# Two score passes of neighbouring images in one round of eight steps, with interleaved key and query stacks

## The chip, the cores and the metric

The kernel runs on one core of a Trainium2 chip. The metric is the device time of one execution in microseconds (us), lower is better. Five engines work in parallel, each through its own queue in order: TensorE (PE, matmuls; PEld is its weight load), VectorE (DVE), ScalarE (ACT), GpSimd (POOL) and SyncE (SP, which here issues the transfers of the image stage). They are tied together by semaphores that the kernel waits on by hand. Matmul results land in PSUM, everything else lives in SBUF.

## The reference, cut to what matters

Sixteen images of 256x256 go through a Haar wavelet reweighting, then through a block with two attentions and a mixture of experts. The part that the change touches is the second one, softmax attention with 16 heads of width 16 over the 256 rows of an image:

```python
hh = _layernorm(h2, ln1_g, ln1_b)          # 256 rows x 256 columns, one image
q, k, v = hh @ Wq, hh @ Wk, hh @ Wv        # 16 heads of width 16
p = softmax(q k^T / sqrt(16))              # 16 heads x 256 x 256
x4 = x3 + (p v) @ Wo
m  = layernorm(x4, ln2_g, ln2_b)           # then router, top-2 of 8 experts
```

The lines stand for the reference's code, cut to names and shapes. Ahead of it, each image passes a small "splat" attention with 16 centres (distances, exponentials, sums, states, output), which gives `h2`. After it, `m` goes to the router, and the experts (8, hidden width 1024) run over sorted tiles of 256 rows, last of all.

## The kernel before, in words

There are five stages: the wavelets (until about 130 us of the profile), the image stage (until 812.7 us), the routing, the experts, and the sum of the expert outputs. The change lies in the image stage, which handles one image after another; the stages behind it start when the last image's router logits are there.

A softmax row needs its maximum first. The kernel computes the scores of an image twice. The **first pass** (`first_scores`, L1613) puts the scores of two heads, 128x1024 values, into one half of the PSUM tensor `big`, and DVE takes the row maxima of them (`maxima`, L1167 to L1172). Eight such sets make an image. Then DVE splits the negated maxima into two f16 parts (`maximum_parts`), PE turns them (L1635), ACT copies them out (L865), and SP sends them by two transfers (L457) as extra rows into the query stack. The **second pass** (`second_scores`, L1623) computes the scores again with these rows, in transposed form and with the maximum already subtracted, and ACT takes the exponentials (`probabilities`, L873). PE then multiplies by the values (`context`, L1651) and projects the output (L1660).

To keep f32 accuracy in f16 matmuls, queries and keys are kept as a high and a low part, stacked on partitions: `kst` and `qst` hold for each of two row groups 16 rows of one part, then 16 rows of the next. SP builds the stacks by 12 transfers for each image (L436).

The order of the work is written out by hand, as one list for each engine and round (`image_round`). Round i runs on PE: output of the splat attention for image i+1, values of image i, the eight first-pass sets of image i with the projections for image i+1 between them, the turned maxima, then the eight second-pass sets of image i with the context matmuls between them. Both passes use the two halves of `big` in turn. Rounds -3 to 3 and 12 to 17 are written out; rounds 4 to 11 are a loop of two rounds.

## Time and profile before

| what | value |
|---|---|
| median of 3 runs | 1365.49 us (1364.27 to 1365.74) |
| profiled execution, time | 1362.12 us |
| profiled execution, span | 1360.4 us |
| PE busy | 1025.7 us, 75% |
| DVE busy | 695.9 us, 51% |
| ACT busy | 466.4 us, 34% |
| POOL busy | 588.9 us, 43% |
| mean granted TensorE clock | 0.829 of full |

The profiled execution's time is 1.7 us above its span: 1.7 us lie around what the profile sees. Busy shares are means over all stages; the expert stage (about 860 to 1340 us) has PE at 90% and more in most slices of the page, the image stage 60% to 80%. The granted clock is the share of 2.4 GHz at which the matmul array ran; 0.50 is its lower level, 1.2 GHz.

### The profile page before, as it was taken

How to read it: one execution, taken by the hardware profiler on the slowest of the kernel's cores; microseconds unless marked ns; L12 is line 12 of the kernel's file. 1: busy time of each engine (PE TensorE's matmuls, PEld its weight loads, DVE VectorE, ACT ScalarE, POOL GpSimd, SP SyncE). 2: the span in 40 equal slices, each digit the busy share in tenths (PEclk: the TensorE clock that was granted, in tenths of full speed). 3: DMA queues.
4: the chain of work that ended last, by engine and by line, in shares of the span. 5: the costliest groups of instructions: out<-in, count | busy, mean ns of one | idle time of the engine just before them, and what ended most of it. 6: DMA issues, size and time to landing. Idle time of an engine off the chain costs nothing.

```text
span 1360.4 us, 26122 instructions
## 1 busy us (share of the span) xinstructions
PE 1025.7 (75%) x7883; PEld 741.6 (55%) x7884; DVE 695.9 (51%) x1719; ACT 466.4 (34%) x912; POOL 588.9 (43%) x673
## 2 busy tenths in 40 slices
PE   5586677688767778777776641499999999999950
PEld 4454434444444444444443321388888899988840
DVE  3962245655554565554555538434444444444427
ACT  2243243344444344444343320233333333333300
POOL 4155100544433544433444473345555555555420
PEclk8798677788787788787788765599999999999975
DMA  7000102112222211121221221022222222222129
GB/s 202 1 1 0 39 25 71 58 54 67 73 74 67 78 48 59 64 78 62 78 79 47 78 76 11 16 65 74 70 69 69 73 66 73 69 73 69 39 67 327
DMA packets 85311, 92.15 MB, mean 68 GB/s; under 512 B 18929, under 2 KB 77585, under 8 KB 85137
## 3 DMA queue, kind: packets, MB, share of 16 engines
q1 hardware_dynamic: 74560, 68.48, 15.8%
q0 software_dynamic: 8400, 22.32, 5.2%
q10 hardware_dynamic: 2304, 0.78, 0.3%
q8 instruction: 23, 0.38, 0.1%
q14 instruction: 24, 0.19, 0.0%
HBM read 51.70 MB, written 27.00 MB: 58 GB/s over the span
## 4 chain that ended last, share of the span: by engine, by line
PE 59%; DVE 13%; SPq 7%; issue 6%; ACT 5%; DMA 4%; POOL 3%; ACTq 1%; DVEq 0%; POOLq 0%
PE acc L1792 15%; PE big L1782 15%; SPq L436 5%; PE big L1609 5%; PE acc L1651 5%; PE py L1660 4%; PE acc L1586 3%; DMA work<-work 2%; PE px L1562 2%; DVE work L1170 2%; PE px L1570 2%; DVE work L1193 2%; ACT expert_w L873 1%; PE py L1676 1%; ACT work L848 1%
## 5 line engine op out<-in xcount | busy, mean ns | idle before, releaser
L1792 PE MATMUL acc<-expert_w,work 128*128 x1872 | 213.6, 275 | 4.9 <-DVE work L1377 4.9
L957 ACT ACTIVATE work<-big,work 128x256 f32<-128x256 f32 x312 | 122.1, 475 | 276.2 <-DVE work L1377 236.8
L1782 PE MATMUL big<-work,expert_w 128*128 128x256 f16 x1872 | 214.1, 275 | 2.9 <-ACT work L950 2.9
L1782 PEld LDWEIGHTS big<-work,expert_w 128*128 x1872 | 184.6, 99 | 26.3 <-issue 3.4
L1792 PEld LDWEIGHTS acc<-expert_w,work 128*128 128x128 f16 x1872 | 182.9, 99 | 26.9 <-issue 5.2
L1170 DVE TENSOR_REDUCE work<-big 128x4 f32<-128x1024 f32 x128 | 151.7, 1220 | 68.1 <-PE big L1609 67.8
L1609 PE MATMUL big<-work 50*128 50x256 f16 (+1 forms) x1024 | 113.1, 333 | 79.0 <-DVE work L1170 44.9
L1388 DVE SCALAR_TENSOR_TENSOR work<-acc,work 128x256 f32<-128x256 f32 x78 | 29.5, 419 | 193.0 <-PE acc L1792 193.0
L1609 PEld LDWEIGHTS big<-work 50*128 50x128 f16 (+1 forms) x1024 | 39.6, 106 | 161.1 <-DVE work L1170 66.0
L690 POOL DMA_INDIRECT y_rows<-work,sidx x78 | 99.6, 1277 | 47.5 <-POOL sidx L687 33.9
L1190 DVE STREAM_TRANSPOSE work<-acc 128x512 f32<-128x512 f32 x32 | 22.9, 717 | 156.6 <-PE acc L1651 156.6
L1377 DVE TENSOR_TENSOR work<-work 128x1024 bf16<-128x1024 f32 x78 | 97.8, 1254 | 2.7
L683 POOL DMA_INDIRECT work<-m_rows,gidx x78 | 77.2, 990 | 45.4 <-POOL gidx L680 33.5
L623 POOL TENSOR_TENSOR work<-work,g2b 128x512 f32<-128x512 f32 x16 | 20.2, 1264 | 157.4 <-ACT work L811 157.4
L873 ACT ACTIVATE work<-big 128x1024 f32<-128x1024 f32 x64 | 64.9, 1021 | 46.7 <-PE big L1609 46.4
L873 ACT ACTIVATE expert_w<-big 128x1024 f32<-128x1024 f32 x64 | 63.3, 1019 | 43.2 <-PE big L1609 42.1
L1586 PE MATMUL acc<-work,mats 128*128 128x256 f32 x256 | 67.9, 412 | 12.4 <-ACT work L848 12.4
L645 POOL TENSOR_TENSOR expert_w<-work,expert_w 128x1024 bf16<-128x1024 f32 (+1 forms) x32 | 68.2, 2133 | 10.2 <-POOL expert_w L640 10.2
L664 POOL TENSOR_SCALAR expert_w<-expert_w 128x256 f32<-128x256 f32 (+1 forms) x64 | 42.9, 691 | 65.7 <-DVE expert_w L1087 65.7
L1586 PEld LDWEIGHTS acc<-work,mats 128*128 128x128 f32 x256 | 49.1, 202 | 26.8 <-ACT work L848 17.4
L636 POOL TENSOR_TENSOR work<-work,wscale 128x1024 f32<-128x1024 f32 x32 | 60.6, 1893 | 0.0
L1660 PE MATMUL py<-mats,work 128*128 128x256 f32 x128 | 56.7, 589 | 3.3 <-DVE work L1196 3.3
(312 smaller groups left out, 1637.2 us busy)
## 6 DMA issues: line engine op xcount, KB each, us to landing
work<-in_L_ffn_W SPq DMA_DIRECT2D x32, 512.0 KB, 4.4
work<-expert_w SPq DMA_DIRECT2D x192, 64.0 KB, 2.6
work<-y_rows SPq DMA_DIRECT2D x32, 256.0 KB, 4.1
h_rows<-work SPq DMA_DIRECT2D x16, 256.0 KB, 2.2
x_rows<-expert_w SPq DMA_DIRECT2D x16, 256.0 KB, 2.3
m_rows<-work SPq DMA_DIRECT2D x16, 256.0 KB, 2.2
mats<-h_rows SPq DMA_DIRECT2D x32, 128.0 KB, 2.2
expert_w<-in_x SPq DMA_DIRECT2D x3, 1024.0 KB, 21.5
```

The source lines that it names most:

```text
L645: g.tensor_tensor(lo[:, part_], raw, hi[:, part_], ALU.subtract).then_inc(w_lo.sem, 1)
L683: g.indirect_dma_start(xg[:, t, :], None, m_dram, bass.IndirectOffsetOnAxis(ap=gidx[:, t:t + 1], axis=0)).then_inc(x_in.sem, 16)
L690: g.indirect_dma_start(y_dram, bass.IndirectOffsetOnAxis(ap=sidx[:, t:t + 1], axis=0), ys[:, t, :], None).then_inc(y_out.sem, 16)
L873: s.activation(probs[u % 4].rearrange("p r c q -> p (r c q)"), big[:, u % 2, :], ACT.Exp, scale=float(DH) ** -0.5).then_inc(exp_done.sem, 1)
L957: last = s.activation(hf[:, f, :], big[:, half, k * TT:(k + 1) * TT], ACT.Gelu_apprx_tanh, bias=b1e[:, bass.ds(e * FC + f, 1)], scale=1.0 ...
L1170: v.tensor_reduce(mx[:, :, :, u].rearrange("p c r -> p r c"), big[:, u % 2, :].rearrange("p (r c k) -> p r c k", r=2, c=NS), AX.X, ALU.max ...
L1377: v.tensor_tensor(h_lo[:, sl], hf[:, sl], h_hi[:, sl], ALU.subtract).then_inc(split_done.sem, 1)
L1586: last = t_.matmul(acc[:, where + o, :], w[:, c, o * P:(o + 1) * P], hhT[:, c, :], start=(c == 0), stop=(c == NC - 1))
L1609: last = t_.matmul(dst[:, r * 512 + c * 256:r * 512 + (c + 1) * 256], x[par][rows, s, c * P:(c + 1) * P], y[par][rows, s, :], start=True, ...
L1660: last = t_.matmul(py[:, t * 256:(t + 1) * 256], ctxn[:, k, t * P:(t + 1) * P], wop[:, k, :], start=(k == 0), stop=(k == 1))
L1782: last = t_.matmul(dst, w[:, bass.ds(e * (NC * F) + (c * F + f * P), P)], x[:, c, :], start=(n == 0 and c == 0), stop=(n == 2 and c == NC ...
L1792: last = t_.matmul(acc[:, 2 * t, :], x[:, f, t * P:(t + 1) * P], w[:, bass.ds(e * (FC * D) + f * D, D)], start=(f == 0 and n == 0), stop=( ...
```

## The change

One round now runs the **second** pass of image i and the **first** pass of image i+1 together, in eight steps. In step s PE issues the first-pass set s of image i+1 into half 0 of `big`, then the second-pass set s of image i into half 1, then some of the other work. DVE takes all maxima from half 0, ACT all exponentials from half 1. All rounds are written out (-5 to 18), and the first three stand between the last images of the wavelet stage.

What goes with it: queries go to `py`, keys to the upper half of `acc`; `hhT`, `qst` and `kst` have three copies; the stacks interleave their parts (row 4d+b instead of 16b+d), so that one transfer fills 32 rows of both row groups, and an image needs 6 of them and one of 4 rows that clears the maximum rows; the maxima go out in two halves of four sets each; the stacks are cleared by six fills and three additions on DVE at the start, where four fills stood; the expert weights are loaded and split in four pieces of 512 columns instead of two of 1024; every engine's list is written anew. The matmul sizes and their number are the same, except that the score matmuls contract over 64 rows of each group instead of 48 or 50.

```diff
-        def first_scores(i, par, s):
-            if s == 0:
-                k_in.wait(pe, i, 6)
-                q_in.wait(pe, i, 6)
-            if s < 2:
-                exp_done.prior(pe, i, 7 + s)
-            else:
-                max_done.wait(pe, i, s - 1)
-            s_written.sig(scores(big[:, s % 2, :], par, s, qst, kst, 3 * DH))
...
+        def first_scores(i, s):
+            if s == 0:
+                k_in.wait(pe, i, 3)
+                q_in.wait(pe, i, 4)
+                max_done.prior(pe, i, 8)
+            else:
+                max_done.wait(pe, i, s)
+            s_written.sig(scores(big[:, 0, :], s, qst[i % 3], kst[i % 3]))
+
+        def second_scores(i, s):
+            if s % 4 == 0:
+                neg_in.wait(pe, i, s // 4 + 1)
+            if s == 0:
+                exp_done.prior(pe, i, 8)
+            else:
+                exp_done.wait(pe, i, s)
+            p_written.sig(scores(big[:, 1, :], s, kst[i % 3], qst[i % 3]))
+
+        def maximum_rows(i, half):
+            negm_ready.wait(pe, i, half + 1)
+            if half == 0:
+                if is_image(i + 1):
+                    hhT_ready.wait(pe, i + 1, 1)
...
+            elif is_image(i + 2):
+                h2_ready.wait(pe, i + 2, 1)
...
+        def image_round(i):
+            n1, n2, n3, n4, c1, c2, c3 = i + 1, i + 2, i + 3, i + 4, i - 1, i - 2, i - 3
+            for s in range(8):
+                if is_image(n1):
+                    first_scores(n1, s)
+                if is_image(i):
+                    second_scores(i, s)
+                if s == 0:
+                    if is_image(i):
+                        maximum_rows(i, 1)
+                    if is_image(c3):
+                        router_logits(c3)
+                if s == 1:
+                    if is_image(c1):
+                        context(c1, 3)
+                    if is_image(n3):
+                        splat_sums(n3)
+                if s == 2:
+                    if is_image(i):
+                        values(i)
+                    if is_image(n3):
+                        splat_states(n3)
+                if s == 3:
+                    if is_image(i):
+                        context(i, 0)
+                    if is_image(c1):
+                        output_projection(c1, 0)
+                    if is_image(n2):
+                        attention_input(n2)
+                if s == 4:
+                    if is_image(c1):
+                        output_projection(c1, 1)
+                    if is_image(n2):
+                        project_k(n2)
+                    if is_image(n1):
+                        maximum_rows(n1, 0)
+                if s == 5:
+                    if is_image(n2):
+                        project_q(n2)
+                    if is_image(n4):
+                        front_turned(n4)
+                    if is_image(i):
+                        context(i, 1)
+                if s == 6:
+                    if is_image(n4):
+                        splat_products(n4)
+                if s == 7:
+                    if is_image(i):
+                        context(i, 2)
+                    if is_image(c2):
+                        router_tokens(c2)
+                    if is_image(n3):
+                        splat_output(n3)
```

The list of DVE, and the stacks on SP:

```diff
+        def image_round(i):
+            n1, n2, n3, n4, n5, c1 = i + 1, i + 2, i + 3, i + 4, i + 5, i - 1
+            if is_image(n2):
+                splat_residual(n2)
+            if is_image(n1):
+                maximum(n1, 0)
+            if is_image(n3):
+                affinities(n3)
+            if is_image(n1):
+                maximum(n1, 1)
+            if is_image(c1):
+                context(c1, 1)
...
+            if is_image(n1):
+                maximum(n1, 6)
+            if is_image(n4):
+                distances(n4)
+            if is_image(i):
                 context(i, 0)
+            if is_image(n1):
+                maximum(n1, 7)
+                maximum_parts(n1, 1)
+            if is_image(n5):
+                front_stats(n5)
...
+        def stack(dst, b, src, landed):
+
+            sp.dma_start(dst[b::4].rearrange("p s q -> p (s q)"), src).then_inc(landed.sem, 16)
```

On PE, a written-out round before reads as follows, from the first-pass sets to the second-pass sets (`big<-work` are scores of either pass, x4 is one set; `acc<-work,mats` are the projections, `px<-ident` and `py<-ident` turned inputs, `big<-ident` the turned maxima):

```order
L1609 MATMUL big<-work 128x256 x12
L1660 MATMUL py<-mats,work 128x256 x2
...
L1609 MATMUL big<-work 128x256 x4
L1586 MATMUL acc<-work,mats 128x256 x4
L1609 MATMUL big<-work 128x256 x4
L1586 MATMUL acc<-work,mats 128x256 x4
L1609 MATMUL big<-work 128x256 x4
L1543 MATMUL px<-ident,work 128x128 x4
L1635 MATMUL big<-ident,work 32x128 x2
L1555 MATMUL px<-cT,work 128x16 x4
L1543 MATMUL py<-ident,work 128x128 x4
L1609 MATMUL big<-work 128x256 x8
```

The first-pass sets come singly here with a projection between them, and the turned maxima stand between the two passes. In a round of the change, from step 1 to step 4, PE's queue reads (`big<-work` x8 is now one set of each pass, first pass ahead; L1714 is the context, L1604 and L1606 the splat sums, L1655 the values, L1612 the splat states, L1726 the output projection):

```order
L1662 MATMUL big<-work 128x256 x8
L1714 MATMUL acc<-expert_w,work 32x256 x8
L1604 MATMUL px<-work,expert_w 128x16 x4
L1606 MATMUL px<-ident,work 16x128 x2
L1662 MATMUL big<-work 128x256 x8
L1655 MATMUL py<-mats,work 128x256 x4
L1612 MATMUL px<-mats,work 16x256 x2
L1662 MATMUL big<-work 128x256 x8
L1714 MATMUL acc<-work 32x256 x8
L1726 MATMUL py<-mats,work 128x256 x2
L1581 MATMUL px<-ident,expert_w 128x128 x4
L1662 MATMUL big<-work 128x256 x8
```

Between any two first-pass sets there is now a second-pass set and some other matmul of the round, in every step.

On DVE, a round before takes the eight maxima in one block, just behind the splat residual and its statistics (L1149 to L1157):

```order
L1149 TENSOR_TENSOR work<-expert_w,px 128x512
L1112 BN_STATS work<-work 128x6 x2
L1115 BN_AGGR work<-work 128x2 x2
L1155 TENSOR_SCALAR work<-work 128x2 x2
L1156 TENSOR_SCALAR work<-work 128x2
L1157 TENSOR_SCALAR work<-work 128x2
L1170 TENSOR_REDUCE work<-big 128x2x2 x8
L1177 CAST work<-work 128x4x8
```

In the change the round's boundary on DVE, from the last maximum of one image to the first of the next, reads (L1202 are the maxima, L1211 and L1212 the split, L1144 to L1157 the statistics of a later image, L1182 to L1190 the splat residual):

```order
L1202 TENSOR_REDUCE work<-big 128x2x2
L1211 CAST work<-work 128x4x4
L1212 TENSOR_TENSOR work<-work 128x4x4
L1144 BN_STATS work<-expert_w 128x6 x2
L1147 BN_AGGR work<-work 128x2 x2
L1156 TENSOR_SCALAR work<-work 128x2
L1157 TENSOR_SCALAR work<-work 128x2
L1182 TENSOR_TENSOR expert_w<-expert_w,px 128x512
L1144 BN_STATS work<-work 128x6 x2
...
L1202 TENSOR_REDUCE work<-big 128x2x2
```

The maxima no longer stand together: other work of the round lies between most of them, and two blocks of it lie between the last of one image and the first of the next.

## Rows read from the trace of the kernel before

**Rows 1.** Windows: length, busy us (instructions) by engine, granted clock, DMA share, GB/s.

```profile
542.31:582.67 40.36, 30.31 (x209) 17.47 (x209) 22.10 (x52) 16.98 (x29) 17.66 (x18) 0.79 0.20 65
```

**Rows 2.** Timeline of ACT: start, us; one copy of the turned maxima per image.

```profile
186.23 0.36 ACT L865 COPY work<-big 32x256 f16<-32x256 f16 x1 [0.88 <-PE big L1635]
222.71 0.36 ACT L865 COPY work<-big 32x256 f16<-32x256 f16 x1 [0.88 <-PE big L1635]
...
301.95 0.36 ACT L865 COPY work<-big 32x256 f16<-32x256 f16 x1 [1.10 <-PE big L1635]
...
623.18 0.36 ACT L865 COPY work<-big 32x256 f16<-32x256 f16 x1 [0.87 <-PE big L1635]
...
740.67 0.36 ACT L865 COPY work<-big 32x256 f16<-32x256 f16 x1 [1.79 <-PE big L1635]
773.29 0.36 ACT L865 COPY work<-big 32x256 f16<-32x256 f16 x1 [13.73 <-PE big L1635]
```

**Rows 3.** Timeline of DVE, the first instruction of the routing: start, us.

```profile
812.69 1.10 DVE L1274 CAST work<-work 128x128 f32<-128x128 int32 x1 [14.26 <-ACTq L934]
```

**Rows 4.** The chain of waits in image 9's round: start, us, what.

```profile
538.36 0.62 SPq L436
...
543.64 0.73 SPq L457
...
544.43 1.99 DMA work<-work
```

**Rows 5.** Waits in four rounds (502.27 to 662.59): total us, times, longest.

```profile
PE big L1609 <- DVE work L1170: 12.6, 4, 3.2
```

**Rows 6.** The chain of waits, PE work at the full clock (one row at the low).

```profile
689.90 1.06 PE py L1660 x4
...
692.67 0.60 PE px L1543 x4
...
694.37 2.01 PE acc L1586 x8
...
711.12 1.86 PE acc L1651 x16
...
715.14 0.32 PE big L1609 x4
715.46 1.00 PE acc L1651 x16
```

**Rows 7.** Timeline of PE: start, us; values, splat products.

```profile
523.58 2.00 PE L1602 MATMUL py<-mats,work 128*128 128x256 f32 x8
...
542.21 1.07 PE L1555 MATMUL px<-cT,work 128*128 128x16 f32 x8
```

**Rows 8.** Windows around single blocks of DVE (residual, context, split, distances, statistics).

```profile
525.74:528.01 2.27, 0.38 (x8) 0.09 (x2) 1.93 (x10) 0.46 (x1) 1.41 (x2) 1.00 0.00 0
518.16:520.18 2.02, 2.02 (x28) 1.56 (x32) 1.91 (x5) 0.82 (x3) 0.00 (x0) 1.00 0.00 0
541.53:541.93 0.40, 0.00 (x0) 0.00 (x0) 0.37 (x3) 0.00 (x0) 0.00 (x0) 1.00 0.48 164
543.64:544.28 0.64, 0.41 (x3) 0.44 (x4) 0.57 (x5) 0.00 (x0) 0.00 (x0) 0.88 0.30 102
549.12:550.55 1.43, 1.31 (x7) 1.31 (x7) 1.24 (x7) 0.13 (x1) 0.00 (x0) 0.50 0.54 183
```

**Rows 9.** The maxima in those four rounds, grouped by line: busy us, mean ns.

```profile
L1170 DVE TENSOR_REDUCE work<-big 128x4 f32<-128x1024 f32 x32 | 38.2, 1222 | 18.6 <-PE big L1609 18.5
```

**Rows 10.** Windows by granted clock, columns as in Rows 1.

```profile
544.10:549.24 5.14, 1.68 (x13) 0.68 (x11) 2.12 (x12) 2.63 (x4) 0.89 (x2) 0.50 0.20 67
549.24:554.40 5.16, 5.16 (x36) 2.94 (x38) 1.12 (x6) 2.26 (x5) 1.23 (x4) 0.50 0.75 253
...
609.00:615.40 6.40, 6.40 (x26) 3.38 (x24) 4.22 (x4) 1.09 (x2) 5.88 (x4) 0.50 0.07 25
```

**Rows 11.** Groups by shape, DVE, whole span: the fill of the key stacks.

```profile
L1045 DVE MEMSET work<- 32x2048 f16 x4 | 7.1, 1765 | 1.9 <-issue 1.4 <-DVE mats L1041 0.5
```

More of the change, by code:

```diff
@@ new lines, in stacks @@
+        def stacks(i):
+            k, q = kst[i % 3], qst[i % 3]
+            p_written.prior(sp, i, 8, back=3)
+            neg_in.prior(sp, i, 2, back=3)
+            sp.dma_start(q[3::32].rearrange("p s q -> p (s q)"), k[7::32].rearrange("p s q -> p (s q)")).then_inc(q_in.sem, 16)
+            k_hi.wait(sp, i, 1)
+            stack(k, 0, qk_hi[:, 512:1024], k_in)
+            stack(k, 2, qk_hi[:, 512:1024], k_in)
+            k_lo.wait(sp, i, 1)
+            stack(k, 1, qk_lo[:, 512:1024], k_in)
+            q_hi.wait(sp, i, 1)
+            stack(q, 0, qk_hi[:, 0:512], q_in)
+            stack(q, 1, qk_hi[:, 0:512], q_in)
+            q_lo.wait(sp, i, 1)
+            stack(q, 2, qk_lo[:, 0:512], q_in)
@@ L479, in _ @@
+        for i in range(FIRST_ROUND, LAST_ROUND + 1):
+            image_round(i)
         for c in (*c_in, y_free, res_in):
@@ L927, in image_round @@
                 probabilities(i, 6)
+            if is_image(c1):
+                expert_tokens(c1)
+            if is_image(i):
                 probabilities(i, 7)
-            if c_:
-                expert_tokens(i - 1)
-        run_rounds(act, image_round)
+            if is_image(n4):
+                affinities(n4)
+        for kind, n in DWT_REST:
+            if kind == "in":
+                column_in(n)
+                coefs_in(n - 1)
+            elif kind == "last":
+                coefs_in(n)
+            elif kind == "logits":
+                band_exps(n)
+            elif kind == "out":
+                rows_half(n)
+                rows_whole(n)
+            elif kind == "round":
+                image_round(n)
@@ L933, in _ @@
+        for i in LATER_ROUNDS:
+            image_round(i)
         logit_read.wait(act, B - 1, 1)
@@ L1527, in _ @@
         last.then_inc(prep_pe, 1)
-        for kind, n in DWT_REST:
-            if kind == "in":
-                columns(n)
-                coefs(n - 1)
-            elif kind == "last":
-                coefs(n)
-            elif kind == "logits":
-                logits(n)
-            elif kind == "out":
-                rows_back(n)
         def turned(dst, src):
@@ L1741, in _ @@
+        for kind, n in DWT_REST:
+            if kind == "in":
+                columns(n)
+                coefs(n - 1)
+            elif kind == "last":
+                coefs(n)
+            elif kind == "logits":
+                logits(n)
+            elif kind == "out":
+                rows_back(n)
+            elif kind == "round":
+                image_round(n)
+        for i in LATER_ROUNDS:
+            image_round(i)
         logit_psum.wait(pe, B - 1, 1)
```

560 lines of the change are left out of this document (256 added, 304 removed).

## The prediction

> **What bounds the kernel now.** I read the windows first, then the times at which each image's turned maxima come out, then the chain of waits in one round, then the waits themselves.
>
> The image stage is one round per image. The copies of the turned maxima stand one round apart: the eight rounds of the loop take (623.18 - 301.95)/8 = 40.15 us each, five full written-out rounds (79.24 + 117.49)/5 = 39.35 us [rows 2]. In such a round PE is busy for 30.3 of 40.4 us at a granted clock of 0.79, DVE for 22.1, ACT for 17.0, POOL for 17.7 [rows 1]. No engine is full: the round is a chain. PE stands still in two places. In the first pass only two sets fit into `big`, so a set waits for a maximum, 12.6 us in four rounds, 3.2 at the longest [rows 5], because the maxima stand behind DVE's other blocks. Between the passes, the maxima must travel from DVE over PE, ACT and SP. SP has eight stack transfers of the next image ahead of them, from 538.36 to 543.64, 5.3 us; the maxima go at 543.64 and land at 546.42 [rows 4]. These gaps cost twice: PE is busy for only 1.68 of 5.14 us in such a stretch and falls to the lower clock, and it stays there for another 5.16 us in which it is busy throughout; elsewhere a low stretch of solid work lasts 6.40 us [rows 10].
>
> **What the change removes.** The maxima go out in halves. The first half leaves in step 4 or 5 and is needed at the next round's step 0; the second leaves at step 0 and is needed in step 4. Both have about 10 us for the 2.8 us that the trip from SP takes [rows 4]. Every maximum has another set's work on PE beside it. So both waits named above go, if the new order does not make others.
>
> **The new round, laid end to end.** The loop that closes on itself is this. DVE's last maximum of an image is followed by the split (0.40), the statistics of a later image (1.43) and the splat residual (2.27), then the first maximum of the next image (1.22): 5.3 us [rows 8, 9]. Only then can PE issue the second first-pass set, and from there to the end of step 6 PE has solid work. At the full clock: 12 sets at 0.32, 3.9; three contexts at 1.00, 3.0; two halves of the output projection at 1.06, 2.1; two projections at 2.01, 4.0 [rows 6]; values 2.0 [rows 7]; two turned inputs at 0.60, 1.2 [rows 6]; splat products 1.07 [rows 7], states taken the same, sums one and a half of it, 3.7 together; turned maxima 0.3, an estimate. That is 20.2 us. Inside it DVE has 22.1 - 9.2 = 12.9 us of work [rows 1] and keeps up. After step 6 DVE still does the distances (0.64), a context block (2.02) and the last maximum (1.22), 3.9 us [rows 8, 9]. Sum: 5.3 + 20.2 + 3.9 = 29.4 us.
>
> Three things come on top.
>
> The clock. In the 5.3 us of the boundary PE has little but one set of each pass, the turned maxima and the router logits, some 2 us, as busy as in the stretch at 544 us in which the clock fell [rows 10]. It should fall here too, and come back 5.2 to 6.4 us after solid work resumes. At the low level a context takes 1.86 against 1.00 [rows 6], so about half of that time is lost: 2.6 to 3.2, I take 2.9. Bounds: 0 if it never falls; 5.2 if a whole low stretch like the one from 544.10 to 554.40, 10.3 us, lies in solid work [rows 10].
>
> Hand-overs. One costs some 0.06 (543.64 + 0.73 to 544.43) [rows 4]; a dozen are on the loop, 0.7. In steps 6 and 7 PE and DVE arrive together by this sum, so each small lateness counts: 1.5 more. 2.2 together is an estimate, bounds 0 and 4.
>
> The score matmuls contract over 64 rows instead of 48 or 50. No row shows 64; a context, which contracts over 128, is paced by its columns as well, so I take nothing. If time went with rows, 64/50 on 12 sets is 1.1 us.
>
> So a round takes 29.4 + 2.9 + 2.2 = 34.5 us, bounds 31.0 (clock up, 1.6 of hand-overs) and 38.2 (5.2 and 3.6).
>
> **What must stay hidden.** The query stack is the last thing that the next round's step 0 needs. After the query projection in step 5 come ACT's copy, two transfers, and one with the low part: three issues at 0.66 (5.3/8) and a flight of 2.0 [rows 4], 4.6 us with 0.6 for the copy. Till the round ends PE still has a turned input 0.6, a context 1.0, a set of each pass 0.64 and the products 1.07, and then DVE's 3.9, together 7.2. Cover 2.6 us; a transfer over 32 rows of twice the size is not in the trace, and up to a flight twice as long it costs nothing. Beyond, each us late is a us per round, for PE's queue stands still at that set with the second pass behind it. SP's queue also holds the weight loads ahead of the maxima; they wait for POOL, whose 17.7 us of work [rows 1] fit into 34.5. The clearing transfer and the third copies wait for nothing late.
>
> **The start.** Four fills of 32x2048, 7.1 us and 1.9 between them [rows 11], become six of half the length (128x1024 in the order of instructions) and three additions of 128x2048. A fill with its wait took 9.0/4 = 2.25; at half of that six make 6.7; an addition has no row, between 0.7 (some two thirds of such a fill's 1.1) and 2.2 each. So -0.2 to +4.3 against 9.0. The first rounds stand between the last wavelet images, which shortens image 0's splat chain and delays these images. I set both together to nothing, bounds -6 and +6.
>
> **The sum.** Image 0's first pass is over at 186.23, image 15's at 773.29, and the routing begins at 812.69 [rows 2, 3], 39.40 later; that tail keeps its steps and I leave it. The rounds at both ends lack work: before, the first took 36.48 and the last 32.62 against 39.35 [rows 2], 9.6 less together; with more rounds short of some image I take 12. Then 186.2 + 15 x 34.5 - 12 + 39.4 = 731.1 against 812.7: 81.6 us less. The profiled execution took 1362.12; the median of the runs is 3.4 above it. 1362.1 - 81.6 + 3.4 = 1284.
>
> **The rivals.**
>
> *The clock holds or hardly falls.* The router logits and the sets might be enough. A round of 30 to 32.5: 1217 to 1254 us. Against it: as thin a stretch fell before [rows 10]. 0.15.
>
> *More waits than laid out.* PE's steps are short, and each begins with a set that waits for the maximum before; every step can have a small gap, and the clock swings more than once a round. A round of 36.5 to 39: 1314 to 1351. The Trainium skill has this as a rule (TensorE: Matmul & The Clock Gate, "A second HAM failure mode: psum-queue depth-cycling"): a PE that idles briefly between groups of matmuls, again and again, swings between its two clocks and loses throughput. By that rule this change invites it; the rows show falls after long gaps only. 0.20.
>
> *The interleaving gains nothing.* DVE's order, with blocks of 2 us between maxima, could hold PE as long as the old waits did. What is left is the loop that goes, 0.8 us [rows 2] in eight rounds, 6 us: 1359. By the skill (Runtime: NRT & Kernel Launch, "Instruction fetch mechanics") a taken branch breaks the sequential fetch, which written-out code avoids; the trace agrees with its 0.8 us. 0.04, half of it within 0.2%.
>
> *Slower.* The clock stays low in the whole 20.2 us of solid work: 20.2 x 1.86 = 37.6, a round of 49, 15 x 49 - 12 = 723 against 587.1: 1501 us. It decides from a round of (587.1 + 12)/15 = 39.9 on, that is 11 us more at the low clock than I take. Late query stacks would pay into the same account. 0.06.
>
> **The numbers.** The forecast case, a round of 32.5 to 36.5, 1254 to 1314 us, has 0.55. A measurement of this kernel tells about 0.2%, 2.7 us, from no change. Faster: 0.55 + 0.15 + 0.20 + 0.02 = 0.92; same 0.02; slower 0.06. The range goes from a round of 31.0 (1231) to one of 38.2 (1340) and holds the forecast case, two thirds of the first rival and three quarters of the second: 0.80.
>
> **What would show it.** In the profile after: a round, read from two neighbouring last maxima, of 33 to 36 us; DVE's maxima released by PE's sets at most for tenths of a us; PE waiting for DVE once a round, ahead of the second first-pass set, 1 to 2 us; one low-clock stretch per round behind it, mean clock 0.85 to 0.9; no wait of PE for stack or maximum transfers; the routing's first instruction near 731 us, and nothing changed behind it. Wrong would be: a second wait in mid-round, a wait for the query stack in step 0, or a clock near 1 or near 0.5 throughout.

## The result and the profile after

The changed kernel takes 1245.34 us (median of 4 runs, 1233.61 to 1248.59) against 1365.32 for the kernel before (4 runs): a ratio of 0.911, 95% interval 0.904 to 0.917, 8.9% faster. The forecast was 1284 us, with a range of 1230 to 1340. The profiled execution took 1242.64 us, its span is 1240.7. Run five times more beside the experiments below, the same kernel took 1234.72 us, ratio 0.905 (0.902 to 0.908). The experiments are compared with that run, by their ratios.

The page of the changed kernel, part 1 (busy time, share of the span, instructions):

```profile
PE 1004.5 (81%) x7915; PEld 758.1 (61%) x7916; DVE 726.6 (59%) x1757; ACT 469.1 (38%) x928; POOL 606.8 (49%) x769
```

PE does nearly the same work (7915 instructions, 7883 before) in less span; its busy time falls by 21 us, most likely because less of it runs at the low clock. The image stage is where the time went. The windows of the changed kernel, from one image's second copy of turned maxima to the next image's (columns as in [rows 1]), and the rest of the program from the last copy on:

```profile
194.93:223.74 28.81, 23.21 (x174) 14.38 (x174) 17.71 (x42) 15.52 (x27) 2.43 (x7) 0.80 0.12 38
...
351.98:383.78 31.80, 28.28 (x211) 18.44 (x211) 24.39 (x54) 17.14 (x31) 18.71 (x25) 0.82 0.26 84
383.78:416.68 32.90, 29.82 (x211) 18.92 (x211) 24.37 (x54) 17.14 (x31) 18.70 (x25) 0.76 0.25 82
...
479.84:509.20 29.36, 25.85 (x211) 16.93 (x211) 25.16 (x54) 17.14 (x30) 18.60 (x25) 0.90 0.28 92
...
572.58:599.33 26.75, 24.33 (x199) 15.12 (x200) 23.49 (x45) 15.56 (x27) 17.47 (x20) 0.91 0.30 100
599.33:626.25 26.92, 20.71 (x181) 12.37 (x181) 22.46 (x40) 14.74 (x24) 19.38 (x22) 0.92 0.31 100
626.25:649.69 23.44, 17.37 (x157) 9.81 (x157) 17.75 (x29) 11.02 (x16) 16.19 (x19) 0.86 0.20 65
649.69:694.46 44.77, 28.01 (x176) 17.58 (x176) 12.12 (x29) 13.21 (x21) 37.25 (x42) 0.65 0.24 79
694.46:1240.70 546.24, 445.43 (x4126) 395.85 (x4126) 265.52 (x421) 149.49 (x361) 256.85 (x284) 0.89 0.26 79
```

The first window begins at 194.93, where [rows 2] had image 0 at 186.23. The eleven rounds from 223.74 to 572.58 take 348.84/11 = 31.7 us each, against 39.35 to 40.15 before. The clock differs from round to round, 0.76 to 0.90, and the length with it. The stretch behind the last copy is 44.77 us (39.40 before), and what follows it has not changed: 546.24 against 547.7. The first instruction of the routing stands at 694.46 instead of 812.69 [rows 3]: 118.2 of the 119.5 us between the two profiled executions.

The chain of waits in the round from 383.78 on (start, us, what):

```profile
384.71 1.14 DVE work L1202
385.84 0.05 issue
385.89 1.04 PE big L1662 x8
386.92 1.86 PE acc L1714 x16
...
392.00 3.71 PE py L1655 x8
395.71 1.50 PE px L1612 x4
397.21 0.54 PE big L1662 x8
397.75 1.00 PE acc L1714 x16
...
408.06 1.23 DVE work L1202
...
409.79 1.06 DVE work L1166
410.86 0.64 DVE work L1223
...
412.70 1.20 DVE work L1202
413.90 0.02 issue
...
417.61 1.14 DVE work L1202
418.74 0.05 issue
418.79 1.03 PE big L1662 x8
```

This is the loop that the prediction laid end to end: the first maximum releases PE's second first-pass set at 385.89; PE works without a pause until the first-pass set of step 6 at 408.06, at half speed until 397.2 (a context at 1.86, values at 3.71) and at full speed behind it (a context at 1.00); then DVE's tail until 413.90; then DVE's boundary until 418.74. 22.17 + 5.84 + 4.84 + 0.05 = 32.90, the whole round.

The waits of PE in four rounds (319.24 to 448.54: total us, times, longest), all that the list names for PE's matmuls, with the maxima's own wait ahead of them:

```profile
DVE work L1202 <- PE big L1662: 22.1, 12, 4.2
...
PE big L1662 <- DVE work L1202: 7.1, 8, 1.4
...
PE px L1696 <- DVE expert_w L1182: 5.6, 4, 1.6
```

PE waits for DVE three times a round, all at the boundary: 1.44 us for the last maximum, 1.2 to 1.6 for the splat residual's addition, which frees `px` for the turned maxima, and 0.34 for the first maximum; 3.2 us together. No wait for a stack or a maximum transfer is in the list. DVE's waits for PE, up to 4.2 us, lie in mid-round, the longest where PE runs at the low clock; they cost nothing, since PE is the one on the path there.

### The profile page after: what moved, and what is told of

The parts are those of the page before. It is cut to its first block, busy times and chain, and to the rows that moved or that the text cites. A ratio compares the mean times of both kernels' runs of the same rounds, so it can differ in the third digit from the quotient of the medians.

```text
span 1240.7 us, 25497 instructions
## 1 busy us (share of the span) xinstructions
PE 1004.5 (81%) x7915; PEld 758.1 (61%) x7916; DVE 726.6 (59%) x1757; ACT 469.1 (38%) x928; POOL 606.8 (49%) x769
## 4 chain that ended last, share of the span: by engine, by line
PE 68%; DVE 19%; issue 4%; DMA 2%; POOL 2%; ACT 2%; ACTq 1%; SPq 0%; DVEq 0%; POOLq 0%
PE acc L1867 17%; PE big L1857 17%; PE big L1662 5%; PE acc L1714 5%; DVE work L1202 5%; PE py L1655 4%; PE py L1726 3%; PE acc L1636 3%; PE py L1636 3%; PE px L1604 2%; DVE work L1144 2%; PE px L1612 2%; PE acc L1549 1%; DMA work<-y_rows 1%; PE acc L1544 1%
## 5 line engine op out<-in xcount | busy, mean ns | idle before, releaser
L1202 DVE TENSOR_REDUCE work<-big 128x4 f32<-128x1024 f32 x128 | 155.5, 1215 | 73.4 <-PE big L1662 73.3
L1662 PE MATMUL big<-work 64*128 64x256 f16 x1024 | 94.7, 309 | 47.7 <-DVE work L1202 41.9
L1662 PEld LDWEIGHTS big<-work 64*128 64x128 f16 x1024 | 43.8, 102 | 92.3 <-issue 50.1
L598 POOL TENSOR_TENSOR work<-work,halfneg 128x2 f32<-128x2 f32 x16 | 11.2, 700 | 137.2 <-DVE work L1157 137.2
L650 POOL TENSOR_TENSOR expert_w<-work,expert_w 128x512 bf16<-128x512 f32 x64 | 74.4, 1162 | 5.1
L634 POOL TENSOR_TENSOR work<-work,wscale 128x512 f32<-128x512 f32 x64 | 67.7, 1057 | 0.0
L614 POOL TENSOR_TENSOR work<-work,halfneg 128x2 f32<-128x2 f32 x16 | 11.3, 706 | 102.4 <-DVE work L1249 102.4
L808 ACT ACTIVATE expert_w<-expert_w,work 128x256 f32<-128x256 f32 x96 | 52.2, 592 | 12.9 <-POOL work L610 12.9
L1424 DVE CAST work<-work 128x1024 f16<-128x1024 f32 x78 | 57.1, 732 | 0.0
L1431 DVE COPY work<-py 128x512 bf16<-128x512 bf16 x39 | 16.6, 425 | 57.9 <-PE py L1844 57.9
```

Source lines behind the costliest of these rows:

```text
L634: g.tensor_tensor(raw, raw, wscale[:].broadcast_to([P, 512]), ALU.mult).then_inc(w_hi.sem, 1)
L650: g.tensor_tensor(lo[:, part_], raw, hi[:, part_], ALU.subtract).then_inc(w_lo.sem, 1)
L1202: v.tensor_reduce(mx[:, :, :, u].rearrange("p c r -> p r c"), big[:, 0, :].rearrange("p (r c k) -> p r c k", r=2, c=NS), AX.X, ALU.max, ne ...
L1662: last = t_.matmul(dst[:, r * 512 + c * 256:r * 512 + (c + 1) * 256], x[rows, s, c * P:(c + 1) * P], y[rows, s, :], start=True, stop=True)
```

## The experiments

The theory: a round is the loop above, with DVE's boundary (4.9), PE's solid work (17.0 at the full clock), DVE's tail (5.8), and 2 to 5 us lost because PE's idle time at the boundary brings the clock down. The rivals are named with each run. Times are medians; ratios are to the kernel before, run beside each of them.

**E1: fill PE's idle time.** `filler(n)` issues n matmuls 128x256 in f32 that nobody reads, into a part of `acc` that is free at the boundary.

```diff
+                full = s == 0 and is_image(n1) and is_image(c1)
+                if full:
+                    half_ready.wait(pe, c1, 1)
+                    filler(4)
                 if is_image(n1):
                     first_scores(n1, s)
                 if is_image(i):
                     second_scores(i, s)
+                if full:
+                    filler(6)
...
+                if full:
+                    filler(4)
```

> The changed kernel, with 14 matmuls more per round that nobody reads: 4 ahead of the first set, 6 behind the two sets of step 0, 4 behind the router logits, all into a part of acc that is free there, so that PE hardly idles at the round's boundary. Theory (the round is a loop of DVE's boundary 4.9 us, PE's solid work 17.0 at the full clock, DVE's tail 5.8, and 4 to 5 lost to the low clock that starts in the boundary's idle time): the clock stays up, a round falls from 31.9 to 27.5 to 29 us, some 1190 us in all (1180 to 1210). Rival 1 (the clock falls for a reason other than this idle time): same clock of 0.76 to 0.83 per round, 1240 to 1250. Rival 2 (the fillers delay the sets behind them): up to 1 us more per round, 1250 to 1260.

1230.6 us, ratio 0.904 (0.901 to 0.906). A round in the windows:

```profile
401.46:431.63 30.17, 29.83 (x239) 20.40 (x239) 23.80 (x54) 17.03 (x30) 18.79 (x25) 1.00 0.27 90
```

The clock is 1.00 in all full rounds, with nothing changed but PE's idle time: the fall is due to this idle time. The theory's time, 1180 to 1210 us, was missed, and the gain over the changed kernel is not clear of noise, because the fill was too much: one f32 matmul of the source is two instructions of the trace, 28 a round that take 6.6 us together, and PE, busy for 29.8 of 30.17 us, became the bound itself. PE's own work is 29.8 - 6.6 = 23.2 us at the full clock, against 26 to 30 in the full rounds above.

What the low clock costs can be read from the same instructions in both kernels, from the second first-pass set to the fourth (here E1, then the changed kernel, whose second set stands at 385.89 above):

```profile
404.18 0.61 PE L1662 MATMUL big<-work 64*128 64x256 f16 x8
...
410.38 0.61 PE L1662 MATMUL big<-work 64*128 64x256 f16 x8
```

```profile
397.14 0.61 PE L1662 MATMUL big<-work 64*128 64x256 f16 x8
```

They take 6.20 us at the full clock and 11.25 in the round shown, 5.05 more. Without this loss that round would take 32.90 - 5.05 = 27.85 us. A round of the changed kernel with a shorter low stretch gives the same length:

```profile
481.95 1.04 PE L1662 MATMUL big<-work 64*128 64x256 f16 x8 [0.34 <-DVE work L1202]
...
489.77 0.61 PE L1662 MATMUL big<-work 64*128 64x256 f16 x8
...
511.41 1.04 PE L1662 MATMUL big<-work 64*128 64x256 f16 x8 [0.69 <-DVE work L1202]
```

It lasts 29.46 us and loses 7.82 - 6.20 = 1.62, which leaves 27.84.

**E5: half the fill** (1, 4 and 2 matmuls).

```diff
-                    filler(4)
+                    filler(1)
...
-                    filler(6)
+                    filler(4)
...
-                    filler(4)
+                    filler(2)
```

> As the kernel with fillers, but 7 instead of 14 per round (1 ahead of the first set, 4 behind the two sets of step 0, 2 behind the router logits): some 3.3 us of PE a round instead of 6.7 at the full clock. With 14 the clock stayed at 1.00, PE was busy 29.8 of 30.17 us and so was the bound itself. Theory: the clock still stays up, PE needs 23.2 + 3.3 = 26.5 us and no longer binds, and the round is the loop without its clock loss, 4.9 + 17.0 + 5.9 = 27.8 us; 2.4 us a round less than with 14, 1196 to 1204 us. Rival 1 (the thinner filling lets the clock fall): rounds of 29.5 to 32, 1220 to 1245. Rival 2 (a round of 30.2 is set by something other than PE): 1228 to 1233.

1213.2 us, ratio 0.889 (0.886 to 0.892).

```profile
277.43:308.23 30.80, 28.64 (x225) 18.87 (x225) 27.30 (x61) 17.00 (x30) 19.69 (x26) 0.94 0.27 88
308.23:335.96 27.73, 26.88 (x225) 17.81 (x225) 23.62 (x47) 17.02 (x30) 17.75 (x24) 1.00 0.29 96
335.96:365.12 29.16, 27.01 (x225) 17.79 (x225) 25.72 (x54) 17.00 (x30) 18.72 (x25) 1.00 0.28 92
```

This fits none of the expected ranges. The clock is 1.00 in most full rounds; in two of eleven it falls to the low level for 3.4 us (0.94 in the window). The windows of 30.80 and 27.73 us are not rounds of two lengths: the copy that bounds them stands late at 308.23, so that seven of DVE's instructions fall into the window before (x61 and x47 for x54). From one last maximum to the next, that round takes 29.37 us, and ten of the eleven full rounds take 29.15 to 29.37:

```profile
302.48 1.19 DVE L1202 TENSOR_REDUCE work<-big 128x4 f32<-128x1024 f32 x1
...
331.85 1.19 DVE L1202 TENSOR_REDUCE work<-big 128x4 f32<-128x1024 f32 x1
```

So these rounds take 1.3 us more than the 27.85 of the loop without clock loss. At the full clock PE comes to the fourth first-pass set before DVE has taken the third maximum, and waits for it (DVE, then PE, in the round from 394.28 on):

```profile
399.79 2.32 DVE L1226 TENSOR_TENSOR work<-work 128x128 f32<-128x128 f32 x2
...
403.76 0.61 PE L1662 MATMUL big<-work 64*128 64x256 f16 x8 [1.25 <-DVE work L1202]
```

27.85 + 1.25 = 29.10, within 0.1 of the round. DVE works there without a pause from the seventh maximum of one image to the third of the next; the pair of multiplications in its context block takes 2.32 us, 0.95 in E1. The section on the hardware says what it meets. The eleventh full round, an early one from 221.31 on in which POOL has only 3.3 us of work, takes 26.97 us: there PE doesn't wait for the third maximum, and one operation of the distances, on the loop, takes 0.19 us instead of 1.06 (27.85 - 0.87 = 26.98).

**E2: one block out of DVE's boundary.** The statistics of a later image go behind the third maximum.

```diff
                 maximum(n1, 2)
+            if is_image(n5):
+                front_stats(n5)
...
                 maximum_parts(n1, 1)
-            if is_image(n5):
-                front_stats(n5)
```

> The changed kernel, with one block of DVE, the statistics of a later image (1.25 us), moved from the boundary to behind the third maximum, where DVE waits 4 us for PE. Theory (DVE's boundary is part of the loop): a round is 1.2 to 1.3 us shorter, or more if the shorter gap lets the clock fall later; 13 full rounds, 1229 us (1220 to 1235). Rival (DVE's total work or PE's turned maxima and router logits set the boundary): no change, 1240 to 1250.

1228.9 us, ratio 0.902 (0.899 to 0.905), some 6 us below the changed kernel's 1234.7; the two intervals overlap, so a gain in time is not shown. The boundary itself became as much shorter as expected: from the end of the last maximum (401.65 + 1.19) to that of the first (405.27 + 1.22) are 3.65 us instead of 4.84.

```profile
401.65 1.19 DVE L1202 TENSOR_REDUCE work<-big 128x4 f32<-128x1024 f32 x1
...
405.27 1.22 DVE L1202 TENSOR_REDUCE work<-big 128x4 f32<-128x1024 f32 x1
```

The rounds went from 31.3 (mean of the same eleven, in the second profile of the changed kernel) to 30.6, with a clock of 0.83 in eight of them. The rest of the 1.2 us may have gone back to the clock: PE's router logits now take 1.10 us, at the full clock, where they took 1.88, so the clock falls later and more of the low stretch lies in solid work. This is argued, not shown. Image 0's second copy stands at 195.87, against 194.93 and 191.76 in the two profiles of the changed kernel, so 1 to 4 us were lost ahead of the full rounds.

**E3: both blocks out.** As E2, and the splat residual's statistics behind the first maximum; the addition stays.

```diff
                 splat_residual(n2)
             if is_image(n1):
                 maximum(n1, 0)
+            if is_image(n2):
+                splat_stats(n2)
             if is_image(n3):
                 affinities(n3)
```

> As the kernel with the statistics moved, and in addition the statistics of the splat residual (1.5 us) go behind the first maximum of the next image; only the split, the residual's addition and the maximum remain in DVE's boundary. Theory: DVE's boundary is 2.3 instead of 4.9 us, but then PE's turned maxima and router logits end it, at the low clock 1.5 us earlier than now, at the full clock 2.5 earlier: a round 1.4 to 2.5 shorter, 1212 to 1227 us. Rival: the affinities and the context block, which now come later, hold PE in the first steps and take the gain back: 1240 or more.

1214.6 us, ratio 0.890 (0.887 to 0.892), inside the theory's 1212 to 1227 and clear of the changed kernel. Rounds alternate between 27.7 and 30.4 us, at clocks of 0.91 and 0.80. PE's longest wait left in the round is the one for the last maximum, 1.44 us:

```profile
399.31 1.04 PE L1667 MATMUL big<-work 64*128 64x256 f16 x8 [1.44 <-DVE work L1204]
```

**E4: the pair of each step swapped**, the second pass ahead of the first.

```diff
-                if is_image(n1):
-                    first_scores(n1, s)
                 if is_image(i):
                     second_scores(i, s)
+                if is_image(n1):
+                    first_scores(n1, s)
```

> The changed kernel with the two sets of each step swapped: the second-pass set is issued ahead of the first-pass set. Theory (PE and DVE hand over to one another only at the boundary and at set 6): the first-pass set of steps 6 and 7 ends one set, 0.27 us, later each, a round 0.3 to 0.6 longer, 1249 to 1254 us. Rival 1 (every step hangs on its first-pass set): 7 times 0.27, 1.9 per round, 1270 us. Rival 2 (the order in a step doesn't matter): 1240 to 1250, nothing to tell apart from the spread of the changed kernel.

1234.2 us, ratio 0.907 (0.904 to 0.910), against 1234.7 and 0.905 (0.902 to 0.908) for the changed kernel. The fifteen rounds take 449.18 us in this profile and 449.36 in that one. Rival 2: which pass comes first in a step makes no difference that can be measured; my 4 to 9 us are not there.

**E7: the changed kernel again.**

> The changed kernel once more, unchanged, on the chip of these runs, for the comparison with the kernels that differ from it by one edit: 1233 to 1250 us, rounds of 29.4 (one short low-clock stretch) to 32.9 (a long one).

1234.7 us, rounds of 29.34 to 32.82.

**E6: a new order without fill.** Both blocks of statistics leave the boundary as in E3, though to other places of the list; besides, DVE's context block goes behind the sixth maximum and the low part of the queries behind the seventh, PE's second context to the end of step 4, ACT's attention input behind the third exponential and its residual input further back. The cut shows a part of DVE's list.

```diff
-                maximum(n1, 5)
-            if is_image(n2):
-                q_low(n2)
-            if is_image(n1):
-                maximum(n1, 6)
-            if is_image(n4):
-                distances(n4)
-            if is_image(i):
-                context(i, 0)
+                                 (n1, lambda n: maximum(n, 5)), (i, lambda n: context(n, 0)), (n1, lambda n: maximum(n, 6)),
+                                 (n2, q_low), (n4, distances), (n1, lambda n: maximum(n, 7)), (n1, lambda n: maximum_parts(n, 1))):
```

> The changed kernel with another order and nothing added. DVE: the boundary keeps only the split, the residual's addition and the first maximum; both blocks of statistics go where DVE waits; the context block of the same image goes from between the last two maxima to behind the sixth; PE takes the second context of a step 5 at the end of step 4, so that this block has its input; ACT takes the attention input behind the third exponential instead of ahead of the second. Theory: neither a DVE boundary nor a DVE tail holds PE any more, PE waits less than 1 us a round, so the clock stays up and a round is PE's own 23.2 us or DVE's 22 to 24: 24 to 26.5 us, 1155 to 1185 us in all. Rival 1 (PE still pauses at the boundary, and the clock falls there as in the kernel with the short boundary): rounds of 27 to 29, 1195 to 1215. Rival 2 (a block that comes later holds PE elsewhere): 1215 and more.

1224.1 us, ratio 0.895 (0.892 to 0.898): rival 2. Two windows and the waiting set on PE:

```profile
217.03:241.00 23.97, 21.89 (x198) 14.08 (x198) 20.94 (x54) 16.26 (x28) 3.41 (x8) 1.00 0.22 72
...
419.66:453.64 33.98, 32.15 (x211) 19.99 (x211) 23.08 (x54) 17.01 (x30) 18.82 (x24) 0.70 0.25 79
```

```profile
412.40 1.04 PE L1636 MATMUL big<-work 64*128 64x256 f16 x8 [1.66 <-DVE work L1203]
```

In the early round, where POOL has only 3.4 us of work, the order does what it should: 23.97 us at the full clock. Later DVE's context block takes 3.35 us between the sixth and the seventh maximum, 1.92 of them in the pair of multiplications that met POOL's work; PE waits 1.66 us for the seventh maximum, the clock falls there, and most of the later rounds become 30.5 to 34.0 us, longer than in E3 (two take 27.1 and 27.3). As several blocks moved at once, that this wait is the whole loss is argued, not shown.

**E9: the short boundary with a small fill.** E3 from round 0 on, 3 matmuls ahead of the first set and 1 behind the two sets of step 0.

```diff
+            if i >= 0 and is_image(n2):
+                splat_stats(n2)
...
+                if full:
+                    half_ready.wait(pe, c1, 1)
+                    filler(3)
...
+                if full:
+                    filler(1)
```

> The kernel with the short boundary (both blocks of statistics out of DVE's boundary, from round 0 on; earlier rounds keep their order), and 4 matmuls a round that nobody reads: 3 ahead of the first set, where PE waits 1.44 us for the last maximum, 1 behind the two sets of step 0. Theory (the rest of the loss in that kernel is the low clock, which that wait starts): the clock stays up, a round is 17.0 of PE, 5.9 of DVE's tail and 2.4 of the short boundary, 25.3 us, and PE needs 23.2 + 1.9 = 25.1; up to 1.4 more where DVE meets POOL. 1160 to 1185 us. Rival 1 (the clock falls in spite of it): rounds of 27.7 and 30.4 as without the fillers, 1205 to 1215 us. Rival 2 (DVE, with some 24 to 25.7 us of work a round, becomes the bound): rounds of 26.5 to 27.5, 1185 to 1200 us.

1188.0 us, ratio 0.872 (0.869 to 0.874). Eight of the eleven full rounds take 26.95 us at a clock of 1.00, three 27.9 to 28.6 at 0.94; above the theory's 25.3, in the range of rival 2. But PE's list of waits shows another wait: for an exponential of ACT, 0.8 us a round, because ACT itself waits for POOL at the attention input ahead of it (10.1 us in the same six rounds).

```profile
PE big L1671 <- ACT work L880: 4.8, 6, 0.8
```

**E12: that exponential first.**

```diff
-            if is_image(n2):
-                attention_input(n2)
             if is_image(i):
                 probabilities(i, 1)
+            if is_image(n2):
+                attention_input(n2)
```

> The kernel with the short boundary and 4 fillers, with two blocks of ACT swapped: the second exponential of a round stands ahead of the attention input instead of behind it. In that kernel PE waits 0.8 us a round for this exponential, because ACT waits for POOL at the attention input. Theory: the wait goes and the loop shortens by up to that, rounds of 26.1 to 26.5 instead of 26.95: 1177 to 1184 us. Rival (DVE, busy 24.2 of 26.95 us, sets the round): no change, 1185 to 1192.

1172.1 us, ratio 0.860 (0.857 to 0.863): faster than both kernels, 14.0% below the one before and 5% below the change, and below the 1177 to 1184 that the theory gave. The round went down by 1.1 us, more than the wait of 0.8; DVE's busy time fell too, from 24.2 to 23.4, and the rounds at 0.94 are gone. Which of these made the rest is not shown.

```profile
400.85:426.69 25.84, 25.59 (x219) 16.69 (x220) 23.43 (x54) 17.08 (x31) 18.94 (x24) 1.00 0.32 104
```

PE is busy for 25.59 of 25.84 us, 1.9 of them fill. It is the bound now, not DVE.

**E8: the kernel before, with the maxima ahead of the stacks on SP.**

```diff
                 store_h2(i + 1)
-                stack_k_high(i + 1, 1 - par)
-                stack_q_high(i + 1, 1 - par)
             if b_:
                 maximum_rows(i, par)
             if a_:
+                stack_k_high(i + 1, 1 - par)
+                stack_q_high(i + 1, 1 - par)
                 stack_k_low(i + 1, 1 - par)
```

> The kernel before with one change on SP: the transfers of the turned maxima stand ahead of the next image's eight stack transfers instead of behind them. In the profile of before the copy of the turned maxima is over at 542.7 and SP issues them at 543.64, so the stacks cost 0.9 us of the gap and not 5.3. Theory (the trip itself and the lack of other work make the gap): 0.9 to 1.5 us a round, 14 to 24 us in all, 1341 to 1351 us. Rival (the queue in front of the maxima makes the gap): 3 us and more a round, below 1320 us. Rival 2 (the stacks, now later, hold the next first pass): 1365 or more.

1350.1 us, ratio 0.989 (0.985 to 0.992), 15 us or 1 us a round. The queue of stacks was a small part of the gap between the passes. That the trip itself, with nothing else to do for PE, was the rest is read from the trace; no run has the interleaved passes without the new stacks, or the reverse.

**E10: the first rounds behind the wavelets.** The three entries of rounds -5 to -3 at the end of the list in which they stood between the last images.

```diff
-    DWT_REST += [("out", 10), ("out", 11), ("round", -5), ("out", 12), ("round", -4), ("out", 13), ("out", 14), ("round", -3), ("out", 15)]
+    DWT_REST += [("out", 10), ("out", 11), ("out", 12), ("out", 13), ("out", 14), ("out", 15), ("round", -5), ("round", -4), ("round", -3)]
```

> The changed kernel with the three first rounds of PE and ACT behind the last wavelet images instead of between them. Theory (the interleaving lets image 0 start while the wavelets run, and costs the wavelets nothing that counts): image 0's first pass ends 2 to 6 us later, 1237 to 1242 us against 1234.7. Rival 1 (the start of image 0 waits for the wavelets anyway): 1232 to 1237. Rival 2 (the inserted rounds hold up the wavelets): 1225 to 1231.

1240.3 us, ratio 0.911 (0.908 to 0.915). The rounds are the same (449.39 us against 449.36); image 0's second copy moves from 191.76 to 194.89, and the span from 1232.9 to 1236.0. The changed kernel's other profile, though, has this copy at 194.93, so the 3.1 us are no more than two profiles of one kernel differ by. The theory's time came out, but the two intervals of the ratio touch, and what the interleaving with the wavelets is worth stays open between nothing and 6 us.

**E11: the kernel before, with its loop written out.**

```diff
-        for i in range(-3, 4):
+        for i in range(-3, B + 2):
             image_round(i, i % 2)
-        with eng.Fori(2, 6) as j:
-            image_round(2 * j, 0)
-            image_round(2 * j + 1, 1)
-        for i in range(12, B + 2):
-            image_round(i, i % 2)
```

> The kernel before with its eight looped rounds written out, nothing else. Theory: the loop costs 0.8 us a round, as its copies of the turned maxima showed (40.15 against 39.35), 6 us in all: 1357 to 1361 us. Rival (the longer code costs as much to fetch): 1363 to 1368 us.

1362.8 us, ratio 1.000 (0.998 to 1.002). Nothing of the 6 us is in the time, so the difference between 40.15 and 39.35 in [rows 2] can't be taken for the loop's cost. In the one profile of this kernel the same eight rounds, from one last maximum to the next, do take 39.67 us each against 40.18, but its first two rounds take 5.2 us more together.

## Why the prediction was right, and where its numbers were off

The direction, the loop and its two ends were right, and the time lies in the range. It lies 9 us under the forecast case of 1254 to 1314, which had most of the chance, and the predicted 1284 was 39 us too high. That the round shown came within 1.6 us of the sum is partly luck: PE's work and the hand-overs were 5.3 us too long, DVE's tail and the clock loss 4.1 too short. The terms, in the order of the sum, with what the changed kernel's traces show:

| term | predicted, us | measured, us |
|---|---|---|
| DVE's boundary | 5.3 | 4.84 |
| PE's solid work at the full clock | 20.2 | 17.1 |
| DVE's tail | 3.9 | 5.84 |
| clock loss | 2.9 (0 to 5.2) | 5.05 in the round shown |
| hand-overs | 2.2 (0 to 4) | 0.05 |
| round | 34.5 (31.0 to 38.2) | 32.9; mean of eleven 31.7 |
| rounds lacking work | -12 | -21 |
| end of image 0's first pass | 0 | +8.7 (+5.5 in the second profile) |
| tail behind the last maxima | 0 | +5.4 |

**PE's solid work** was the term most mis-sized: 22.17 us in the chain, less the 5.05 of clock loss that E1 gives, is 17.1. My 20.2 took durations from rows, end of the last matmul included, where the next group starts earlier (an output projection of 1.06 hands on after 0.97, a pair of sets after 0.54, not 0.64), and it put the splat products and the second-pass set of step 6 ahead of the tail, which starts at the first-pass set before them. To take nothing for the 64 rows was right: two score sets at the full clock take 0.61 us with 50 rows (at 784.76 in the kernel before) and 0.61 with 64 (at 397.14 above).

**DVE's tail** left out the seventh maximum (1.23), which starts it, and the distances took 1.5 us instead of 0.64, as one of their operations met POOL's work (1.06 us, see the section on the hardware).

**The clock** did what the main forecast said: it fell once a round at the boundary. It stayed low longer than the 5.2 to 6.4 us of solid work that I took from [rows 10] in the round shown, 11.3; in the round from 481.95 it was some 3.6. E1 confirms the cause, since filling the idle time alone brings 1.00. One reading of [rows 10] was off: its first stretch is at the low level from its start (0.50), so the idle time that brought the clock down is the one ahead of it, 540.80 to 544.10, where PE was busy for 1.52 of 3.30 us at 1.00.

**Hand-overs**: a guess of 1.5 us for small lateness in steps 6 and 7 has no counterpart in the chain. The small gaps between DVE's own instructions are counted in its boundary and its tail.

**The ends**: the first round and the last three are 105.9 us together where four full ones would be 126.8. In sum the fifteen rounds came 50.7 us under the forecast (454.8 against 505.5), start and tail 14.1 over it, the rest 2 under. The end of image 0's first pass alone is more than the 6 that I allowed in this profile, and just inside in the second. But the image starts no later: its first score set stands at 170.65 before and at 170.19 in the changed kernel.

```profile
170.65 1.03 PE L1609 MATMUL big<-work 48*128 48x256 f16 x8
```

```profile
170.19 0.39 PE L1662 MATMUL big<-work 64*128 64x256 f16 x4
```

From its first maximum to its last, the first pass of image 0 takes 19.7 us instead of 14.1, as its sets now stand in a round with other work between them, and the copy behind them comes 2.0 us later. The step that I left out is this one: the first round has no second pass to hide, but has the length of a mixed round all the same. The fills and additions at the start took 8.4 us (32.03 to 40.43 in the profile), against 8.5 before (32.31 to 40.76). Of the 5.4 us of the tail, 3.3 lie ahead of image 15's last second-pass set, which stands 14.9 us behind the last copy instead of 11.5, with the round's other work between the sets; what the other 2 us are was not looked into.

**The rivals.** The time lies where the rival "the clock hardly falls" put it, 1217 to 1254, but not for its reason: the clock fell in every round. "More waits than laid out": three short waits a round, all at the boundary, none in mid-round. "The interleaving gains nothing" rested on the loop's 0.8 us, which E11 does not find in the time. "Slower" would have needed 11 us more of solid work at the low clock; the round shown has some 5 more than I took.

**What the prediction said of the old gap**, 5.3 us of stacks ahead of the maxima, sounded larger than it was. The copies of the maxima were over at 542.7 and left at 543.64; E8 gives 1 us a round. The interleaving took away the other part too, which no order of SP's queue could.

**What would show it**: one low stretch a round, no wait for stacks or maxima, and nothing changed behind the routing came true. A round of 33 to 36 did not, nor a mean clock of 0.85 to 0.9 (0.76 to 0.83 in most), nor the routing at 731 (694.5); PE's single wait of 1 to 2 us was three of 3.2 together.

## What to carry to other kernels

Lay the loop that closes on itself end to end, with start-to-start times from the trace, and look for what stands on it: here DVE's two blocks between two maxima, not the engines' busy shares. Two passes that wait on each other's results can be interleaved over neighbouring items, and the pause that is left is then worth more than its length, because PE's clock falls in it: here 3.2 us of waits cost another 1.6 to 5. Shorten the pause first, and fill what remains with no more matmuls than fit into it; a fill that is too large becomes the bound.

## What the runs showed of the hardware

**A short pause costs the clock for much longer than it lasts.** In E6 the clock is at the low level for 20.5 us from the set on for which PE waited 1.66 us, with PE busy for 19.6 of them, and most such rounds took 30.5 to 34.0 us, where an early round of the same order, with less of POOL's work and 13 matmuls fewer, took 23.97 without the wait. The same changed kernel has rounds of 29.46 and 32.90 us with the same instructions, and the length of the low stretch makes 3.43 of these 3.44 us. Its runs spread over 1.2% (1233.61 to 1248.59). Not every pause costs the clock: in E5 PE waits 1.25 us in mid-round at 403.76 and the clock stays at 1.00.

**DVE's operations can stretch when POOL works.** In the changed kernel the same line runs in two lengths (timeline of DVE, and of POOL at the same time):

```profile
389.89 1.85 DVE L1226 TENSOR_TENSOR work<-work 128x128 f32<-128x128 f32 x2
...
409.79 1.06 DVE L1166 SCALAR_TENSOR_TENSOR work<-work,csq_b 128x32 f32<-128x32 f32 x1
...
411.81 0.49 DVE L1226 TENSOR_TENSOR work<-work 128x128 f32<-128x128 f32 x2
```

```profile
389.40 1.15 POOL L626 TENSOR_TENSOR work<-work 128x512 bf16<-128x512 f32 x1
390.51 1.09 POOL L634 TENSOR_TENSOR work<-work,wscale 128x512 f32<-128x512 f32 x1
...
409.65 1.16 POOL L650 TENSOR_TENSOR expert_w<-work,expert_w 128x512 bf16<-128x512 f32 x1
```

L1226 takes 0.49 us where POOL is idle (its next work starts at 415.61) and 1.85 where it meets two of POOL's operations; L1166 ends at 410.85, POOL's L650 at 410.81. Both have two inputs; a cast with one, L1211, does it too, 0.17 us in most rounds and 1.14 in E5 at 317.98, beside POOL's L650 from 317.93 to 319.09. That the one waits for the other is read from these times, no run took POOL's work away. The Trainium skill (SBUF — State Buffer, "Who interferes with whom") says that DVE and GpSimd share a port pair under an exclusive lock, on which the later one waits for the other's whole instruction; the trace agrees, with ends 0.04 us apart. It sets what is left to gain: in E5 L1226 takes 2.32 us ahead of the third maximum, for which PE then waits 1.25, and in E6 it takes 1.92 ahead of the wait at which the clock falls.

**A loop of two rounds cost nothing** that 0.25% could show (E11, ratio 1.000). The Trainium skill (Runtime: NRT & Kernel Launch, "Instruction fetch mechanics") warns of taken branches; a branch every 80 us does not show here.
